# Graph attention in tile pairs: 14 instead of 12 of a pair's 24 probability tiles turned by DMA

### Which function is being tuned?

```python
h = jnp.maximum(_layernorm(x, axis=-1), 0.0)               # x: 6144 x 128
anchor_adj = jnp.einsum('md,de,ne->mn', h, weight, input)  # 6144 x 6144
scores = jnp.where(adj > 0, anchor_adj, NEG_PAD)           # adj: 6144 x 6144, int32
atten = jax.nn.softmax(scores / 0.07, axis=1)
return x + atten @ input
```

### Which lines change?

In the units 2 and 5 of each pair the second tile too goes to the DMA transpose, so that these units have three such tiles and one for TensorE. A pair then has 14 DMA tiles and 10 TensorE tiles. The planes' ring, before and after the transpose, has eight slots. The new tile (a = 1) has its split made at the step at which that of a = 2 is made. The step at which a tile is multiplied follows from its kind, as before.

```diff
-PLANE_RING = 6
+PLANE_RING = 8
...
-DMA_TILES = (2, 2)
+DMA_TILES = (2, 2, 3)
...
-    SPLIT_HI = {2: STEPS + 1, 3: STEPS + 3}
-    SPLIT_LO = {2: STEPS + 1, 3: STEPS + 3}
+    SPLIT_HI = {1: STEPS + 1, 2: STEPS + 1, 3: STEPS + 3}
+    SPLIT_LO = {1: STEPS + 1, 2: STEPS + 1, 3: STEPS + 3}
...
     def crosses(u, a):
-        return a >= PER_UNIT - DMA_TILES[u % 2]
+        return a >= PER_UNIT - DMA_TILES[u % len(DMA_TILES)]
```

### Where does the old version spend its time?

How to read it: one execution, slowest core, us unless ns; L and a number is a source line. 1 busy time by engine, 2 the same in 40 slices (tenths; PEclk the granted TensorE clock), 3 DMA queues, 4 the chain that set the end, 5 groups by cost and what they waited for, 6 DMA issues and landing times. The chain is left out here.

```text
span 945.7 us, 19245 instructions
## 1 busy us (share of the span) xinstructions
PE 913.4 (97%) x6507; PEld 663.1 (70%) x6507; DVE 814.0 (86%) x1523; ACT 712.9 (75%) x1544; POOL 517.2 (55%) x798
## 2 busy tenths in 40 slices
PE   4859999999999999999999999999999999999997
PEld 3326777777777777777777777777777777777776
DVE  4899889889988888898898988888888988998863
ACT  4457778777777877777877777877777877777786
POOL 1117656556566466565565565664665655656444
PEclk9999999999999999999999999999999999999999
DMA  9569999999999999999999999999999999999856
GB/s 309 193 229 234 262 264 250 251 251 247 278 264 253 267 267 280 256 264 267 263 285 274 275 252 266 268 249 279 269 260 269 243 277 242 276 252 272 160 102 114
DMA packets 328752, 237.24 MB, mean 251 GB/s; under 512 B 306256, under 2 KB 315600, under 8 KB 316368
## 3 DMA queue, kind: packets, MB, share of 16 engines
q1 hardware_dynamic: 328656, 236.04, 101.7%
HBM read 157.35 MB, written 3.15 MB: 170 GB/s over the span
## 5 line engine op out<-in xcount | busy, mean ns | idle before, releaser
L363 POOL TENSOR_TENSOR planes<-probs,planes 128x256 f16<-128x256 f32 x576 | 416.1, 744 | 362.1 <-ACT planes L545 362.1
L707 DVE CUSTOM_DVE_ANT_0 probs<-ps_scores,adj_in,s_unscale 128x1024 f32<-128x1024 f32 x288 | 368.4, 1279 | 18.5 <-issue 0.9
L553 ACT ACTIVATE probs<-probs,exp_bias 128x1024 f32<-128x1024 f32 x288 | 331.9, 1152 | 15.9 <-DVE exp_bias L721 15.9
L534 ACT CAST pt_hi<-ps_pt 128x512 f16<-128x512 f32 x288 | 167.9, 583 | 183.3 <-PE ps_pt L433 181.8
L727 DVE TENSOR_TENSOR pt_lo<-ps_pt,pt_hi 128x512 f16<-128x512 f32 x288 | 197.6, 686 | 86.3 <-ACT pt_hi L534 85.4
L417 PE MATMUL ps_scores<-ut_hi,h_hi 128*128 128x512 f16 x576 | 219.0, 380 | 17.4 <-DVE unit_max L707 12.5
L419 PE MATMUL ps_scores<-ut_hi,h_lo 128*128 128x512 f16 x576 | 219.0, 380 | 0.0
L418 PE MATMUL ps_scores<-ut_lo,h_hi 128*128 128x512 f16 x576 | 218.8, 380 | 0.0
L690 DVE TENSOR_SCALAR adj_in<-adj_in 128x1024 f32<-128x1024 int32 x288 | 216.2, 751 | 0.0
L545 ACT CAST planes<-probs 128x256 f16<-128x256 f32 x576 | 203.3, 404 | 0.1
L433 PEld LDWEIGHTS ps_pt<-ident,probs 128*128 128x128 f32 x1152 | 144.2, 141 | 53.4 <-issue 0.7
(11 more groups left out here) (67 smaller groups left out, 667.9 us busy)
## 6 DMA issues: line engine op xcount, KB each, us to landing
adj_in<-adj SPq DMA_DIRECT2D x96, 1536.0 KB, 7.3
planes_t<-planes SPq DMA_TRANSPOSE x288, 6.5
x_in<-x SPq DMA_DIRECT2D x6, 512.0 KB, 4.0
probs<-v SPq DMA_DIRECT2D x6, 512.0 KB, 6.7
y<-out_sb SPq DMA_DIRECT2D x24, 128.0 KB, 3.0
w_sb<-w SPq DMA_DIRECT2D x1, 64.0 KB, 3.5
```

Source lines behind the costliest of these rows:

```text
L363: last = nc.gpsimd.tensor_tensor(planes[:, s, 1, :, b, :], p, planes[:, s, 0, :, b, :], ALU.subtract)
L553: nc.scalar.activation(piece, piece, ACT.Exp, bias=exp_bias[:, b:b + 1], scale=1.0, accum_out=unit_sum[:, b, u:u + 1]).then_inc(exp_done[b ...
L707: nc.vector.tensor_tensor_reduce(out=probs[:, slot[j, b, u], :], in0=ps_scores[:, n % 2, :], in1=adj_in[:, n // ADJ_UNITS % ADJ_RING, n % ...
```

### How fast was the old version?

| what | before |
|---|---|
| median of 3 runs | 949.68 us (948.22 to 949.72) |
| the profiled execution | 947.57 us, span 945.7 us |
| TensorE matmul busy | 913.4 us, 97% |
| VectorE, ScalarE, GpSimd busy | 814.0, 712.9, 517.2 us |
| granted TensorE clock, mean | 0.996 |
| DMA | 237.24 MB, 251 GB/s; hardware queue 101.7% of 16 engines' span |
| ScalarE, split of one tile: turned by TensorE (L534); for DMA (L545, two instructions) | 583 ns; 2 x 404 ns |
| low part of one tile: VectorE (L727); GpSimd (L363, two instructions) | 686 ns; 2 x 744 ns |

### What did the forecast say?

TensorE was taken to bound the kernel: from 949.7 us, two turns fewer in each of 24 pairs save 20.6 us, less 1 to 2 us for new waits, fill and drain, giving 931 us, range 926 to 947.

### Faster or slower?

The kernel now needs 4.6% more time.

The kernel after took 994.49 us (median of 4 runs, 987.24 to 1003.4), against 949.04 us before (4 runs, 948.22 to 949.72): 1.0456 times as long, 95% interval 1.0421 to 1.0491. Ratios leave out the runs that count as slow, more than 1.5% above the quickest of their kernel: the 1003.4 us here, and further down three of the four with the adjacency on ScalarE's queue, the profiled one among them. The forecast was 931 us, range 926 to 947. The profiled execution, 987.24 us, is the quickest of the four.

The account below looks back on a forecast made before the run.

Parts of the forecast that it names:

- TensorE bounds the kernel before, and a turn costs it 0.43 us, 20.6 us in all: Mid run, TensorE is busy 37.0 of 37 us; each of 24 pairs drops two 0.43 us turns, saving 20.6 us.
- ScalarE, VectorE and GpSimd do not become the limit: Per pair VectorE loses two 686 ns splits, ScalarE gains 0.45 us, GpSimd rises to some 24.6 of 36 us; none limits.
- Two more transposes cost DMA 2.5 us a pair: Nine transposes, with hardly any adjacency loaded, took 1.26 us each on all 16 engines; two more a pair are 2.5 us.
- The DMA line leaves 10 to 12% idle, about 4 us a pair, so the added transposes just fit: Mid-run DMA digits show about 4 us idle a pair; the shorter pair takes 0.9, and the added transposes just fit.
- Later landings can be borne: A tile is multiplied ten steps, some 15 us, after its split, so DMA transposes may land later without harm.
- The way named to the other side: If only half the 4 us idle fills, pairs become DMA-bound at 37.5 us, kernel 962 us; chance of slower 0.12.

### Why was the prediction wrong?

The main cause: the one queue that issues both the adjacency loads and the DMA transposes, with the DMA engines behind it, became the limit. With 14 transposes a pair takes it 38.9 us, while TensorE with two turns fewer needs 36.1 us and needed 36.9 us before. With the two added transposes left out (their tiles still split, the planes' ring back at six slots, and TensorE multiplying a constant buffer in their place) the kernel took 936.65 us in place of 994.49; with one added transpose a pair in place of two, 961.59 us.

- **TensorE bounds the kernel before, and a turn costs it 0.43 us, 20.6 us in all: right.** With the change in place and two thirds of the adjacency's bytes left out, TensorE was busy for all 37 of 37 us mid run, a pair took 0.83 us less than before (forecast 0.86), and the kernel took 930.88 us, 18 us less; the forecast was 931 us. The saving is real where DMA leaves it.
- **ScalarE, VectorE and GpSimd do not become the limit: right.** In that run they carry the added splits, at 29.8, 33.2 and 25.7 of 37 us, and TensorE never waits for them in that window.
- **Two more transposes cost DMA 2.5 us a pair: right in size.** 1.26 us each was forecast; with none, one and two of the added transposes a pair took 36.65, 37.67 and 38.90 us, about 1.1 us each and 2.25 us for two. The full price may be a little more, as most pairs of the run with none go at TensorE's own pace of 36.11 us.
- **The DMA line leaves 10 to 12% idle, about 4 us a pair, so the added transposes just fit: this step failed.** Digits below 9 in the profile's DMA line were taken for free time. Between 500 and 520 us the line of the kernel after has as many of them, 12 of 40, though its queue never pauses there: they do not tell of room. Over 200 to 800 us DMA moved 264 GB/s before and 264 after, and the packet time that stood beside the busy times read for the forecast was 1.11 of the window, a figure it did not use. What was free shows on SyncE's queue: what its gaps exceeded 0.11 us by was 32.6 us in 600, so 2.0 us in a pair of 36.9, against some 2.25 us more work and 0.8 us less time.
- **Even those 2.0 us were not all free.** By them the queue's own work was 34.9 us a pair. With 12 transposes and the faster TensorE the pauses were gone (1.6 us in 600) at 36.65 us a pair, and an issue took 2.67 us on average in place of 2.54 us: part of the backlog had been draining in the pauses. Nor is the figure steady: before, seven pairs on end had 0.3 us of pauses in all, and with the larger ring alone and the same time it was 46.1 us in 600. So with 12 transposes kept, the queue let through some 12 of the 18 us that TensorE could save, and every added transpose was beyond it.
- **"Later landings can be borne" for a tile used some 15 us after its split: failed with it.** Slack absorbs a delay that stays, but a queue that is slower than its consumer eats any slack. The time between a tile's planes and the end of its issue grew from between 1.6 and 6.5 us to between 8.9 and 14.4 us, until tiles landed 0.05 us before their use and TensorE waited for them.
- **The way named to the other side**, a pair bound by DMA at 37.5 us and 962 us in all, has the right mechanism. The pauses came to just the half of 4 us that it allowed for, but they could not be filled; at 38.9 us a pair it was mis-sized by 1.4 us, and at a chance of 0.12 for slower it was held too unlikely.

What remains open is whether the limit is the DMA engines or how the queue feeds them. Cutting each adjacency load into three, with all bytes kept in the one queue, gave 1004.11 us, so a long load at the head is not what costs. With two thirds of the adjacency's bytes left out, and the same issues, the long issues went (1.74 in place of 4.93 us), so it is bytes and not issues that fill the queue. Issuing the adjacency from ScalarE's queue gave 1121.25 us, and the transposes' issues stayed long there without an adjacency load in their own queue; that speaks for the engines that both queues share, but does not show it, as the two streams also slowed one another. The Trainium skill's page "DMA: Bandwidth & Descriptors", section "Issuing engines are not separate DMA queues", says that DMAs of different issuers run on the same 16 engines and interleave, and that a second issuer saves only the time to start them. That fits the absence of a gain; the loss beyond that is this run's.

### What carries over to other kernels?

Before moving work to a DMA queue, look at the issuing queue's timeline: instructions that follow each other within 0.1 us, or issues several times their shortest duration (1.2 against 5 us here), say that the queue is backing up, even if no engine waits for it yet. Then compare its work per repeat with the time that the bounding engine will need after the change, not before; here the faster TensorE alone took up the queue's pauses. The digits of a DMA line are no measure of what is left. Slack in the schedule hides latency and not a shortage of throughput.

### What did the runs show of the hardware?

- A transpose of 128 x 1024 two-byte elements, 256 KB, took 1.26 to 1.29 us to issue in a run of them, and from one start to the next it was 1.37 us (median of 111 from the third on behind a load, kernel after): 262,144 B / 1.37 us = 191 GB/s. The Trainium skill's page "Advanced Engine Details and Errata", section "X-Bar Transpose (TRN2)", expects 350 to 400 GB/s; here the measurement decides, and at about half that speed the forecast's price from the trace was the better one.
- The transpose issued second behind a 1,536 KB load holds its queue for 4.8 to 4.9 us at the median; behind a 512 KB load, 1.74 us.
- In the waits view SyncE's long issues stand as waits for GpSimd's planes. That was not what held them: in the kernel after, one 5.10 us issue began at 488.96 us, its planes done at 477.13 us.

```profile
SPq L283 <- POOL planes L363: 451.6, 202, 5.6
```

- Transposes on one queue beside large loads on another slowed both at times: a transpose took up to 33.0 us to land and up to 16.3 us to issue, where one queue for both kept to 9.8 and 6.4 us, though the medians of landing lay close, at 7.2 and 6.8 us over 200 to 800 us. Why was not tried.
